# Graph kernel on one core: the router's search spread over the turns of the first sum, and the nodes' rows normalised on ScalarE beside the graph's search

## The chip, the cores and the metric

One NeuronCore of a Trainium2 chip runs the whole program. The metric is the device time of one execution in microseconds. The engines are TensorE (PE in the profile; PEld is its weight load), VectorE (DVE), ScalarE (ACT), GpSimd (POOL) and SyncE (SP). Each runs its own list of instructions, and they wait for one another by semaphores; transfers are issued by SP, or by POOL when the rows to move are chosen by an index.

## The reference

A graph of 3125 nodes with 256 features and 50000 edges passes four layers, each of the form `x = x + layer(layernorm(x))`. Only the first and the edge lists matter here.

```python
w = softmax(raw_weights)                    # 256 numbers
wx = layernorm(x) * w                       # 3125 x 256
for k in (1, 2):                            # two SAGE layers
    agg = segment_sum(h[src], dst)          # 50000 edges
    mean = agg / max(degree, 1)
    h = relu(h @ W_self.T + mean @ W_neigh.T + b) + h     # h = wx at first
x = x + h
```

The second layer (slices), the third (graph attention over the same edges) and the fourth (a router with attention over 32768 other edges, then four experts) follow. So two edge lists have to be sorted by destination: the graph's, before anything can be summed, and the router's, which is wanted only much later.

## The kernel before

Nodes lie in 25 buckets of 128 (T = 26 tiles with a padded one). Edges are put in chunks of 128 that all have their destination in one bucket: 416 chunks for the graph, 288 for the router.

**The search** (class `Finding`, pieces 0 to 5 of `vector`) finds each edge's slot. On VectorE it compares all edges' buckets with 25 numbers in one operation (L336: 125 x 10000 elements for the graph, 128 x 6400 for the router), scans the whole comparison in one operation (L338), takes the counts (L339, L340), works out bases in small steps after two matmuls (L345 to L354), adds a base to each of the 25 buckets' parts (L359, 25 operations) and turns the result to slots (L366 to L382). For the graph the 25 parts are summed on TensorE (L396), for the router by a reduce on VectorE (L368).

**The stages** up to the second layer run one after the other; a `Block` ends with all engines waiting for one another.
1. `find_slots`: the graph's search. SP also issues six loads (x, 3.4 MB, among them) and writes zeros to a table in HBM.
2. `place_edges`: 290 of 400 columns of edges are placed by one-hot matmuls, made by VectorE and ScalarE (L211 to L245); the other 110 by indirect scatters from POOL (L477). Beside them VectorE takes the statistics of one tile of x per turn (L527).
3. `layer_stats` and `weighted_rows`: mean and 1/deviation of the nodes (L542 to L558), softmax of the 256 weights (L570 to L578), then for each of 26 tiles `(x - mean) * w` on VectorE (L582) and the scaling by 1/deviation on ScalarE (L598), and 13 stores of two tiles to HBM from SP (L604).
4. `sage(1)`: a load of its weights (L1452, a block of its own), then `gather_sum`: 26 turns of 16 chunks. POOL gathers the 128 source rows of a chunk from HBM (L771) into a ring of 16 buffers, VectorE makes a one-hot (L781), TensorE multiplies (L852) into one of 4 banks, VectorE adds the bank to the bucket's tile in `acc` (L790). POOL may issue gather k once product k-16 is done. `OwnProducts` makes each tile's own product beside it, one per turn. The router's search runs in the same loop: VectorE leaves the loop after turns 2, 5, 8, 11, 14 and 17 for one piece each. Then `dense` makes the tile products and stores the rows.
5. `sage(2)`: again a load (L1452) and `gather_sum`, now with the router's placing beside it.

Of the kernel before, what the change touches and what calls it, by code (L numbers as in the profile page):

```python
# [15 lines left out]
F32 = mybir.dt.float32  # L16
# [7 lines left out]
P = 128  # L24
# [270 lines left out]
class Finding:  # L295
# [3 lines left out]
    PIECES = 6  # L299

# [12 lines left out]
    def vector(self, dve, v, piece):  # L313
# [4 lines left out]
        oh3, pre3 = (x[:, :].rearrange("p (b j) -> p b j", b=BUCKETS) for x in (oh, pre))  # L318
        if piece == 0:
# [16 lines left out]
            v.do(nv.tensor_tensor(oh3, mid(hi[:, :], BUCKETS), last(c.iota[0:E, 0:BUCKETS], J), ALU.is_equal))  # L336
        if piece == 1:
            v.do(nv.tensor_tensor_scan(pre[:, :], oh[:, :], c.zero[0:E, 0:1].broadcast_to([E, BUCKETS * J]), 0.0, ALU.add, ALU.add))  # L338
            v.do(nv.tensor_copy(tot[0:E, 0, 1:BUCKETS + 1], pre3[:, :, J - 1]))  # L339
            nv.tensor_tensor(tot[0:E, 1, 0:BUCKETS], tot[0:E, 0, 1:BUCKETS + 1], tot[0:E, 0, 0:BUCKETS],  # L340
                             ALU.subtract).then_inc(c.totals.sem, 1)
        if piece == 2:
# [10 lines left out]
            v.do(nv.tensor_tensor(tot[0:E, 6, 0:BUCKETS], tot[0:E, 6, 0:BUCKETS], tot[0:E, 0, 0:BUCKETS], ALU.subtract))  # L353
            v.do(nv.tensor_scalar(tot[0:E, 6, 0:BUCKETS], tot[0:E, 6, 0:BUCKETS], -1.0, None, ALU.add))  # L354
        if piece == 3:
            self.shares_at = v.at + v.n
            for b in range(BUCKETS):
                at = slice(b * J, b * J + J)
                v.did(nv.scalar_tensor_tensor(pre[:, at], pre[:, at], tot[0:E, 6, b:b + 1], oh[:, at], ALU.add, ALU.mult))  # L359
# [51 lines left out]
def finding_tensors(nc, edges, chunks, pre):  # L411

    E, J = edges
    with (
# [4 lines left out]
        nc.sbuf_tensor(f"oh_{chunks}", [E, BUCKETS * J], F16) as oh,  # L419
# [3 lines left out]
        yield di, si, hi, slot, ti, tj, oh, pre, tot, toti, begun  # L423


def find_slots(nc, c, dst, src, placing, out, spots_dram, behind=()):

    with (
        nc.sbuf_tensor("pre", [GRAPH_EDGES[0], BUCKETS * GRAPH_EDGES[1]], F32) as pre,
        finding_tensors(nc, GRAPH_EDGES, GRAPH_CHUNKS, pre[:, :]) as tensors, nc.psum_tensor("found", [P, 2, 512], F32) as found, nc.Block() as block,  # L430
    ):
        finding = Finding(nc, c, placing, out, tensors, found[:, :, :])
        stored_at = c.stored.base

        @block.sync
        def _(sp):
# [6 lines left out]
            for at in range(0, wide, P):  # L443
                n = min(P, wide - at)
                sp.dma_start(cells[:, at:at + n], c.zero[:, 0:n]).then_inc(c.stored.sem, 16)
            sp.wait_ge(c.loaded.sem, finding.loaded_at)
            sp.wait_ge(c.stored.sem, stored_at + 16 * -(-wide // P))
            c.stored.base += 16 * -(-wide // P)

        @block.vector  # L450
        def _(dve):
            v = Steps(dve, c.dve_step)
            for piece in range(Finding.PIECES):
                finding.vector(dve, v, piece)
            v.end()
# [7 lines left out]
        finding.end()  # L463


def place_edges(nc, c, placing, out, spots_dram):

    with (
# [23 lines left out]
        def _(dve):  # L492
            v = Steps(dve, c.dve_step)

            dve.wait_ge(c.opened, 16 * 6)
            with dve.Fori(0, T) as i:
                v.enter(i, 1, T)
                for u in range(n):
                    placing.vector_step(dve, i, n, u)
                v.did(tile_stats(nc, c, i))  # L500
                v.leave()
            with dve.Fori(T, groups) as i:
                for u in range(n):
                    placing.vector_step(dve, i, n, u)
# [55 lines left out]


def weighted_rows(nc, c):

    ready_at, scaled_at, stored_at = c.ready.base, c.scaled.base, c.stored.base
# [2094 lines left out]
```

## Time and profile before

| what | value |
|---|---|
| median of 3 runs | 3457.32 us (3456.56 to 3461.96) |
| profiled execution: its own time | 3462.05 us |
| its span in the profile | 3460.3 us |
| granted TensorE clock, mean | 0.856 of full speed |
| DVE busy | 2433.6 us, 70% |
| POOL busy | 2085.0 us, 60% |
| PE busy | 2578.0 us, 75% |
| ACT busy | 887.9 us, 26% |

The span is that of the hardware's records; 1.75 us of the profiled execution lie around it. Durations are those of the profiled execution. A busy share is a mean over stages with different limits, so the stages of the section before are read one by one.

### The profile page before, as it was taken

What the parts mean: (1) busy time and instruction counts of PE and PEld (TensorE: products, weight loads), DVE (VectorE), ACT (ScalarE), POOL (GpSimd) and SP (SyncE); (2) the same over time, 40 slices, a digit from 0 to 9 for tenths busy, and PEclk for the clock granted to TensorE, in tenths of its full rate; (3) what the DMA queues carried; (4) which work ended last, traced back from release to release, by engine and by line L of the source; (5) the groups of instructions that cost most, each with busy time, mean ns of one, the idle gap of its engine ahead of it and who ended that gap; (6) DMA issues with size and microseconds to landing.
All of it is one profiled execution on the core that took longest, in us unless ns stands there. A gap on an engine that the chain in (4) does not pass through costs nothing. (4 is left out here: it accounts for less than half of the span.)

```text
span 3460.3 us, 54804 instructions
## 1 busy us (share of the span) xinstructions
PE 2578.0 (75%) x11383; PEld 1791.6 (52%) x11384; DVE 2433.6 (70%) x8545; ACT 887.9 (26%) x2541; POOL 2085.0 (60%) x2135
## 2 busy tenths in 40 slices
PE   3954675777677777787877778867878784588888
PEld 1212343445433443533756666655666663577777
DVE  7966656555777777687677777766666666577777
ACT  1961000001333333221223333332111112222224
POOL 1765777774677777100057777755777773277773
PEclk9986777877899999898878888877888886599999
DMA  2004334434333334200034444433433433111133
GB/s 76 1 6 119 91 107 113 133 107 91 105 107 107 106 106 106 38 0 0 14 101 111 110 110 109 110 57 95 107 107 107 108 107 56 35 43 34 26 13 79
DMA packets 125358, 273.48 MB, mean 79 GB/s; under 512 B 41530, under 2 KB 67700, under 8 KB 124660
## 3 DMA queue, kind: packets, MB, share of 16 engines
q0 software_dynamic: 92608, 229.36, 27.3%
q1 hardware_dynamic: 32564, 41.96, 3.6%
q8 instruction: 77, 1.26, 0.2%
q14 instruction: 109, 0.89, 0.1%
HBM read 249.40 MB, written 21.66 MB: 78 GB/s over the span
## 5 line engine op out<-in xcount | busy, mean ns | idle before, releaser
L771 POOL DMA_INDIRECT g<-table_dram,graph_src x832 | 812.0, 976 | 336.0 <-PE sum L852 165.4
L852 PE MATMUL sum<-g,oh 128*128 128x257 f32 x1664 | 651.9, 488 | 361.5 <-DMA g<-table_dram,graph_src 141.7
L1242 PE MATMUL sum<-g,oh 128*128 128x260 f32 (+1 forms) x1664 | 561.2, 496 | 223.0 <-DVE oh L1169 112.2
L852 PEld LDWEIGHTS sum<-g,oh 128*128 128x128 f32 x1664 | 305.4, 223 | 649.3 <-issue 326.4
L790 DVE TENSOR_TENSOR acc<-acc,sum 128x257 f32 x832 | 352.2, 423 | 361.2 <-PE sum L852 323.3
L1242 PEld LDWEIGHTS sum<-g,oh 128*128 128x128 f32 x1664 | 392.3, 247 | 341.3 <-DVE oh L1169 137.0
L1118 POOL DMA_INDIRECT g<-heads_dram,graph_src x416 | 406.2, 976 | 131.3 <-issue 91.7
L1118 POOL DMA_INDIRECT g<-head_dram,graph_src x416 | 403.5, 970 | 131.2 <-issue 96.3
L1137 DVE TENSOR_TENSOR acc<-acc,sum 128x260 f32 (+1 forms) x832 | 352.5, 424 | 31.2 <-PE sum L1242 9.0
L1285 POOL DMA_INDIRECT g<-router_dram,router_src x288 | 272.4, 946 | 99.7 <-issue 79.4
L883 POOL MEMSET weights<- 128x1664 f32 (+2 forms) x3 | 3.2, 1063 | 478.9 <-ACTq L878 452.6
L781 DVE TENSOR_SCALAR oh<-iota,graph_place 128x128 f32<-128x128 f32 x864 | 258.7, 303 | 9.7 <-PEq L1448 9.6
L1218 PEld LDWEIGHTS look<-edm,ohT 128*128 128x128 f32 x1664 | 240.6, 210 | 38.1 <-issue 21.9
L227 ACT ACTIVATE router_left<-router_where,router_field 128x128 f16<-128x128 f16 x474 | 164.2, 393 | 360.5 <-DVE router_where L211 360.4
L1183 ACT COPY ohT<-flip 128x512 f32<-128x512 f32 x208 | 120.3, 579 | 510.1 <-PE flip L1208 509.9
L1128 DVE TENSOR_SCALAR oh<-iota,graph_place 128x128 f32<-128x128 f32 x832 | 246.2, 299 | 3.4 <-PEq L937 3.4
L1153 DVE TENSOR_TENSOR weights<-g,look 128x32 f32<-128x32 f32 (+1 forms) x208 | 36.6, 176 | 293.0 <-DMA g<-head_dram,graph_src 155.8
L1218 PE MATMUL look<-edm,ohT 128*128 x1664 | 219.9, 257 | 8.4 <-ACT ohT L1183 5.0
L477 POOL DMA_INDIRECT spots_dram<-graph_pair,graph_cell x110 | 136.6, 1241 | 107.5 <-issue 107.5
L1194 ACT ACTIVATE g<-g 128x64 f32<-128x64 f32 x416 | 110.7, 336 | 322.8 <-DVE g L1158 322.8
L2206 PE MATMUL hidp<-table,w 128*128 128x256 f32 (+1 forms) x832 | 192.6, 381 | 0.8 <-PEq L1275 0.8
L2220 PE MATMUL eprod<-w,hid 128*128 128x256 f32 x800 | 187.7, 383 | 0.0
(415 smaller groups left out, 4128.2 us busy)
## 6 DMA issues: line engine op xcount, KB each, us to landing
g<-table_dram,graph_src POOLq DMA_INDIRECT x832, 2.8
table_dram<-table SPq DMA_DIRECT2D x26, 260.0 KB, 2.4
x<-in_x SPq DMA_DIRECT2D x2, 3328.0 KB, 13.3
g<-heads_dram,graph_src POOLq DMA_INDIRECT x416, 2.8
g<-head_dram,graph_src POOLq DMA_INDIRECT x416, 2.8
g<-router_dram,router_src POOLq DMA_INDIRECT x288, 2.3
w<-in_w SPq DMA_DIRECT2D x8, 512.0 KB
heads_dram<-table SPq DMA_DIRECT2D x13, 272.0 KB, 2.2
```

Source lines behind the costliest of these rows:

```text
L771: nc.gpsimd.indirect_dma_start(out=g[:, k % RING, :], out_offset=None, in_=c.dram, in_offset=bass.IndirectOffsetOnAxis(ap=slots.src[:, k:k ...
L781: nv.tensor_scalar(oh[:, u, :], c.iota[:, 0:P], slots.place[:, bass.ds(k, 1)], None, ALU.is_equal).then_inc(c.onehots.sem, 1)
L790: nv.tensor_tensor(at, at, total[:, u % 4, 0:W], ALU.add).then_inc(c.added.sem, 1)
L852: nc.tensor.matmul(total[:, u % 4, 0:W], oh[:, u, :], g[:, u, 0:W], start=True, stop=True).then_inc(c.summed.sem, 1)
L1118: nc.gpsimd.indirect_dma_start(out=g[:, k % RING, :], out_offset=None, in_=dram, in_offset=bass.IndirectOffsetOnAxis(ap=slots.src[:, k:k + ...
L1128: nv.tensor_scalar(oh[:, k % RING, :], c.iota[:, 0:P], slots.place[:, k:k + 1], None, ALU.is_equal).then_inc(c.onehots.sem, 1)
L1137: nv.tensor_tensor(at, at, total[:, k % QUAD, 0:W], ALU.add).then_inc(c.added.sem, 1)
L1218: ins = nc.tensor.matmul(look[:, q % banks, u, 0:2 * heads], oht[:, q % 2, u, :], flat(c.edm[:, bass.ds(tiles[u], 1), 0:2 * heads]), start ...
L1242: nc.tensor.matmul(total[:, u, 0:W], oh[:, k % RING, :], g[:, k % RING, 0:W], start=True, stop=True).then_inc(c.summed.sem, 1)
L1285: nc.gpsimd.indirect_dma_start(out=g[:, k % RING, :], out_offset=None, in_=dram, in_offset=bass.IndirectOffsetOnAxis(ap=slots.src[:, k:k + ...
L2206: ins = self.nc.tensor.matmul(self.hidp[:, half % 3, hb % 2, 0:cols], self.w1[:, e % 2, k, hb * P:(hb + 1) * P], self.xt[:, k, pair * 2 * ...
L2220: ins = self.nc.tensor.matmul(self.prod[:, d % 2, 0:D], self.hid[:, n % 2, hb, u * P:(u + 1) * P], self.w2[:, e % 2, hb, :], start=(hb == ...
```

## The change

The graph's and the router's searches no longer make one comparison and one scan of all 25 buckets. A function `count` compares and scans one bucket, a function `share` adds its base. In the graph's search they are called 25 times in a row. In the first sum five of either are done inside each of ten turns (1 to 5 for `count`, 8 to 12 for `share`), after the one-hots of steps 1, 4, 7, 10 and 13; the short pieces in between are done after turns 0, 5, 7, 12 (two pieces) and 15. A scan that starts anew in each bucket makes one subtraction of the counts and one of the bases fall away.

The nodes' rows move out of stage 3, which is gone, into `find_slots`. ScalarE takes each tile's sum and its sum of squares (26 activations each with a running sum), the softmax's exponentials, the square root, and then normalises the 26 tiles; POOL works out the negated means and fills the table's last columns; SP stores the rows behind its loads. The rows in HBM are no longer multiplied by the softmax. It goes into the four blocks of the first SAGE layer's weights instead (by feature, on ScalarE), and VectorE multiplies each tile of the table by it in the first sum, one tile per turn, since the residual needs it. Both SAGE layers' weights are loaded in `find_slots` with the rest, so the two loading blocks are gone. The statistics of x are gone from `place_edges`.

```diff
@@ Finding
-            v.do(nv.tensor_tensor(oh3, mid(hi[:, :], BUCKETS), last(c.iota[0:E, 0:BUCKETS], J), ALU.is_equal))
         if piece == 1:
-            v.do(nv.tensor_tensor_scan(pre[:, :], oh[:, :], c.zero[0:E, 0:1].broadcast_to([E, BUCKETS * J]), 0.0, ALU.add, ALU.add))
-            v.do(nv.tensor_copy(tot[0:E, 0, 1:BUCKETS + 1], pre3[:, :, J - 1]))
-            nv.tensor_tensor(tot[0:E, 1, 0:BUCKETS], tot[0:E, 0, 1:BUCKETS + 1], tot[0:E, 0, 0:BUCKETS],
-                             ALU.subtract).then_inc(c.totals.sem, 1)
+            nv.tensor_copy(tot[0:E, 1, 0:BUCKETS], pre3[:, :, J - 1]).then_inc(c.totals.sem, 1)
...
+    def count(self, v, b):
+
+        nv, c, E, J = self.nc.vector, self.c, self.placing.E, self.placing.J
+        at = bass.ds(b * J, J)
+        v.do(nv.tensor_scalar(self.oh[:, at], self.hi[:, :], c.iota[0:E, bass.ds(b, 1)], None, ALU.is_equal))
+        v.did(nv.tensor_tensor_scan(self.pre[:, at], self.oh[:, at], c.zero[0:E, 0:1].broadcast_to([E, J]), 0.0, ALU.add, ALU.add))
+
+    def share(self, v, b):
+
+        J = self.placing.J
+        at = bass.ds(b * J, J)
+        v.did(self.nc.vector.scalar_tensor_tensor(self.pre[:, at], self.pre[:, at], self.tot[0:self.placing.E, 6, bass.ds(b, 1)],
+                                                  self.oh[:, at], ALU.add, ALU.mult))
@@ find_slots
+                if piece == 1:
+                    for b in range(BUCKETS):
+                        finding.count(v, b)
+                        if b == BUCKETS // 2:
+                            dve.wait_ge(c.opened, 16 * n)
+                            v.do(nv.tensor_reduce(m[:, 0:1], row(c.rows, "raw"), AX.X, ALU.max))
+                            v.did(nv.tensor_scalar(m[:, 1:2], m[:, 0:1], -1.0, None, ALU.mult))
+                            c.negated = v.at + v.n
+                    v.wait()
+                if piece == 3:
+                    finding.shares_at = v.at + v.n
+                    for b in range(BUCKETS):
+                        finding.share(v, b)
+                    dve.wait_ge(c.act_step.sem, c.rooted)
+                    v.did(nv.reciprocal(m[:, 3:4], m[:, 2:3]))
+                    v.do(nv.reciprocal(rstd, square))
+                    v.did(nv.tensor_tensor(shift, away, rstd, ALU.mult))
+                    c.normal = v.at + v.n
+                    v.did(nv.tensor_scalar(wf[:, :], wf[:, :], m[:, 3:4], None, ALU.mult))
+                    v.did(nv.tensor_scalar(c.w_soft[:, :], c.w_soft[:, :], m[:, 3:4], None, ALU.mult))
+                    c.softened = v.at + v.n
...
+            act.wait_ge(c.opened, 16 * n)
+            for t in range(T):
+                ins = nc.scalar.activation(rows(t), c.x[:, t, :], ACT.Identity, accum_out=total[:, t:t + 1])
+            a.did(ins)
+            act.wait_ge(c.pool_step.sem, c.centred)
+            for t in range(T):
+                ins = nc.scalar.activation(rows(t), c.x[:, t, :], ACT.Square, bias=away[:, t:t + 1], accum_out=square[:, t:t + 1])
+            a.do(ins)
+            act.wait_ge(c.dve_step.sem, c.negated)
+            a.did(nc.scalar.activation(c.w_soft[:, :], row(c.rows, "raw"), ACT.Exp, bias=m[:, 1:2], accum_out=m[:, 2:3]))
+            a.did(nc.scalar.activation(wf[:, :], c.feat[:, 6:8], ACT.Exp, bias=m[:, 1:2]))
+            a.did(nc.scalar.activation(square, square, ACT.Sqrt, bias=c.eps[:, 0:1], scale=1.0 / D))
+            act.wait_ge(c.dve_step.sem, c.normal)
+            for t in range(T):
+                nc.scalar.activation(rows(t), c.x[:, t, :], ACT.Identity, scale=rstd[:, t:t + 1], bias=shift[:, t:t + 1]).then_inc(c.scaled.sem, 1)
+            act.wait_ge(c.dve_step.sem, c.softened)
+            for h in range(4):
+                a.did(nc.scalar.activation(c.sw[0][:, h, :], c.sw[0][:, h, :], ACT.Identity, scale=wf[:, h % 2:h % 2 + 1]))
...
+            pool.wait_ge(c.act_step.sem, c.summed_rows)
+            p.did(nc.gpsimd.tensor_scalar(away, total, -1.0 / D, None, ALU.mult))
+            p.do(nc.gpsimd.memset(c.table[:, :, D:SUM_ROW], 0.0))
+            p.did(nc.gpsimd.memset(c.table[:, :, D:D + 1], 1.0))
...
+            sp.wait_ge(c.pool_step.sem, c.tailed)
+            for i in range(T // 2):
+                sp.wait_ge(c.scaled.sem, scaled_at + 2 * i + 2)
+                sp.dma_start(c.dram.rearrange("(t p) f -> p t f", p=P)[:, 2 * i:2 * i + 2, :],
+                             c.table[:, 2 * i:2 * i + 2, 0:SUM_ROW]).then_inc(c.stored.sem, 16)
+            c.stored.base = stored_at + 16 * (-(-wide // P) + T // 2)
+            sp.wait_ge(c.stored.sem, c.stored.base)
@@ gather_sum
-            cuts = [0] + ([2 + 3 * piece for piece in range(Finding.PIECES)] if finding else []) + [turns]
+            cuts = [0, 1, 6, 8, 13, 13, 16, turns] if finding else [0, turns]
...
+                            if u % 3 == 1 and u // 3 < each:
+                                if piece == 1:
+                                    finding.count(v, (i - lo) * each + u // 3)
+                                else:
+                                    finding.share(v, (i - lo) * each + u // 3)
@@ OwnProducts.step
+        if part == "vector" and u == 5 and not self.residual:
+
+            eng.wait_ge(c.rows_in.sem, self.rows_at + i + 1)
+            rows = flat(c.table[:, bass.ds(i, 1), 0:D])
+            nc.vector.tensor_tensor(rows, rows, c.w_soft[:, :], ALU.mult)
@@ sort_and_sage
-    layer_stats(nc, c)
-    weighted_rows(nc, c)
```

## Rows read from the trace of the kernel before

**Rows 1.** Windows by stage: busy us (instructions) by engine, PE clock, DMA share, GB/s
```profile
0.00:74.66 74.66, 21.55 (x56) 11.53 (x57) 56.02 (x73) 1.49 (x2) 2.27 (x10) 1.00 0.24 88
74.66:255.25 180.59, 142.60 (x584) 38.07 (x584) 153.12 (x644) 152.58 (x523) 136.56 (x110) 0.92 0.08 4
255.25:281.65 26.40, 0.00 (x0) 0.00 (x0) 14.34 (x44) 14.82 (x32) 0.00 (x1) 0.50 0.47 151
281.65:824.90 543.25, 380.91 (x978) 205.38 (x978) 323.54 (x918) 19.79 (x51) 417.09 (x415) 0.74 0.40 108
```

**Rows 2.** Line L477, the scatters of the placing
```profile
L477 POOL DMA_INDIRECT spots_dram<-graph_pair,graph_cell x110: 1182/1217/1380, 75.5 to 248.2; - x110
```

**Rows 3.** Line L771: the gathers of the first sum, then of the second
```profile
L771 POOL DMA_INDIRECT g<-table_dram,graph_src x416: 942/946/13474, 281.6 to 825.2; - x139
...
L771 POOL DMA_INDIRECT g<-table_dram,graph_src x416: 942/946/1022, 877.1 to 1396.4; - x139
```

**Rows 4.** Timeline of POOL in the first sum: start us, us, operation
```profile
329.30 7.42 POOL L771 DMA_INDIRECT g<-table_dram,graph_src  x1 [0.30 <-issue]
...
392.06 13.47 POOL L771 DMA_INDIRECT g<-table_dram,graph_src  x1 [0.30 <-issue]
...
529.11 5.63 POOL L771 DMA_INDIRECT g<-table_dram,graph_src  x1 [0.30 <-PE sum L852]
```

**Rows 5.** Timeline of DVE in the same stretches; line L359
```profile
329.07 6.82 DVE L336 TENSOR_TENSOR oh<-hi,iota 128x6400 f16<-128x6400 f32 x1
...
391.30 13.49 DVE L338 TENSOR_TENSOR_SCAN x<-oh,zero 128x6400 f32<-128x6400 f16 x1
...
L359 DVE SCALAR_TENSOR_TENSOR x<-x,tot,oh x25: 471/472/477, 523.9 to 533.5; 128x256 f32<-128x256 f32 x25
...
589.29 10.88 DVE L368 TENSOR_REDUCE slot<-x 128x256 f32<-128x6400 f32 x1
```

**Rows 6.** Timeline of DVE in the graph search
```profile
16.15 10.58 DVE L336 TENSOR_TENSOR oh<-hi,iota 125x10000 f16<-125x10000 f32 x1
26.76 20.99 DVE L338 TENSOR_TENSOR_SCAN pre<-oh,zero 125x10000 f32<-125x10000 f16 x1
...
65.36 0.42 DVE L362 TENSOR_SCALAR begun<-iota,tot 25x416 f32<-25x416 f32 x1
```

**Rows 7.** Window of the graph search after 30 us
```profile
7.00:30.00 23.00, 0.00 (x0) 0.00 (x0) 17.98 (x15) 0.00 (x0) 0.00 (x0) 1.00 0.77 285
30.00:75.00 45.00, 21.85 (x58) 11.65 (x58) 36.74 (x49) 0.00 (x0) 0.00 (x0) 0.99 0.00 0
```

**Rows 8.** Timeline of ACT elsewhere: activations with a running sum
```profile
2308.21 0.42 ACT L1687 ACTIVATE folded<-folded 128x256 f32<-128x256 f32 x1 [8.99 <-POOL table L1672]
...
2308.62 0.40 ACT L1687 ACTIVATE folded<-folded 128x256 f32<-128x256 f32 x1
```

**Rows 9.** Timeline between the placing and the first gather
```profile
262.28 11.76 SPq L604 DMA_DIRECT2D table_dram<-table  x13
276.86 0.36 SPq L1452 DMA_DIRECT2D sw<-in_sage  x1
...
280.93 1.79 DVE L781 TENSOR_SCALAR oh<-iota,graph_place 128x128 f32<-128x128 f32 x8 [9.62 <-PEq L1448]
...
281.65 1.03 POOL L771 DMA_INDIRECT g<-table_dram,graph_src  x1 [32.27 <-POOLq L1448]
```

**Rows 10.** Timeline of the load ahead of the second sum
```profile
872.55 0.35 SPq L1452 DMA_DIRECT2D sw<-in_sage  x1
876.46 0.26 DVE L211 TENSOR_SCALAR router_where<-iota,router_spot 128x128 f16<-128x128 f16 x1 [6.58 <-PEq L1448]
```

**Rows 11.** Line L1507; timelines of DVE and POOL around 1900 us
```profile
L1507 DVE TENSOR_TENSOR x<-x,table x26: 418/419/422, 894.9 to 1390.9; - x26
...
1900.44 1.09 DVE L1167 TENSOR_TENSOR g<-g 128x256 f32<-128x256 f32 x3
...
1901.21 1.14 POOL L1118 DMA_INDIRECT g<-heads_dram,graph_src  x1 [0.30 <-issue]
```

More of the change, by code:

```diff
@@ L410, in finding_tensors @@
 @contextmanager
-def finding_tensors(nc, edges, chunks, pre):
+def finding_tensors(nc, edges, chunks, pre, spare=None):
     E, J = edges
@@ L422, in finding_tensors, with find_slots @@
     ):
-        yield di, si, hi, slot, ti, tj, oh, pre, tot, toti, begun
-def find_slots(nc, c, dst, src, placing, out, spots_dram, behind=()):
+        yield di, si, hi, slot, ti, tj, oh[:, :] if spare is None else spare, pre, tot, toti, begun
+def find_slots(nc, c, dst, src, placing, out, spots_dram, behind):
+    n = len(behind)
+    E, J = GRAPH_EDGES
+    spare = c.acc[0:E, :, :].rearrange("p t f -> p (t f)")[:, 0:BUCKETS * J // 2].bitcast(F16)
+    scaled_at, stored_at = c.scaled.base, c.stored.base
@@ L431, in find_slots, with _ @@
     ):
         finding = Finding(nc, c, placing, out, tensors, found[:, :, :])
-        stored_at = c.stored.base
+        total, away, square, shift, rstd = (c.bn[:, :, k] for k in range(5))
+        acted, pooled = c.act_step.base, c.pool_step.base
+        c.summed_rows, c.squared, c.rooted, c.centred = acted + 1, acted + 2, acted + 5, pooled + 1
+        @block.vector
+        def _(dve):
+            v = Steps(dve, c.dve_step)
+            nv = nc.vector
+            for piece in range(Finding.PIECES):
+                if piece == 1:
[19 more added lines that the diff above has]
+                    c.softened = v.at + v.n
+                finding.vector(dve, v, piece)
+            v.end()
@@ new lines, in _ @@
+        @block.scalar
+        def _(act):
+            a = Steps(act, c.act_step)
+            rows = lambda t: c.table[:, t, 0:D]
+            act.wait_ge(c.opened, 16 * n)
[16 more added lines that the diff above has]
+                a.did(nc.scalar.activation(c.sw[0][:, h, :], c.sw[0][:, h, :], ACT.Identity, scale=wf[:, h % 2:h % 2 + 1]))
+            a.end()
@@ L443, in _ @@
             for at in range(0, wide, P):
-                n = min(P, wide - at)
-                sp.dma_start(cells[:, at:at + n], c.zero[:, 0:n]).then_inc(c.stored.sem, 16)
+                sp.dma_start(cells[:, at:min(at + P, wide)], c.zero[:, 0:min(P, wide - at)]).then_inc(c.stored.sem, 16)
             sp.wait_ge(c.loaded.sem, finding.loaded_at)
[L447 to L455, printed above, removed]
+            sp.wait_ge(c.pool_step.sem, c.tailed)
[5 more added lines that the diff above has]
+            sp.wait_ge(c.stored.sem, c.stored.base)
         @block.tensor
@@ L493, in _ @@
             v = Steps(dve, c.dve_step)
[L495 to L502, printed above, removed]
+            with dve.Fori(0, groups) as i:
                 for u in range(n):
@@ L2605, in graph_kernel @@
     c.dram = nc.dram_tensor("table_dram", (T * P, SUM_ROW), F32).ap()
-    sort_and_sage(nc, c, ins, slots, rslots)
+    c.table = nc.alloc_sbuf_tensor("table", [P, T, ROW], F32)
+    c.acc = nc.alloc_sbuf_tensor("acc", [P, T, SUM_ROW], F32)
+    with (
+        nc.sbuf_tensor("sw0", [P, 4, D], F32) as sw0, nc.sbuf_tensor("sw1", [P, 4, D], F32) as sw1, nc.sbuf_tensor("w_soft", [P, D], F32) as w_soft,
+    ):
+        c.sw, c.w_soft = (sw0, sw1), w_soft
+        sort_and_sage(nc, c, ins, slots, rslots)
     slice_layer(nc, c, ins)
```

105 lines of the change are left out of this document (35 added, 70 removed).

## The prediction, made before the changed kernel ran

> **What bounds the kernel now.** I read the busy time by stage first [rows 1]. Four stages are touched. In the graph's search (0 to 74.66 us) VectorE is the worker, 56.0 of 74.7 us, and ScalarE all but idle (1.49 us). In the placing (to 255.25 us) VectorE and ScalarE are both busy for some 153 of 180.6 us, but the stage ends with POOL: the last of 110 scatters starts at 248.2 us [rows 2], long after the last product. The next stretch (to 281.65 us) is a chain of statistics, softmax, rows, stores and a load of weights; TensorE does nothing in it. The first sum takes 543.25 us.
>
> The sum's own view is the line of the gathers [rows 3]. In the second sum 416 gathers go from 877.1 to 1396.4 us, 519.3 / 415 = 1.25 us from one to the next, and the longest takes 1.022 us: POOL issues without a break and sets the pace. In the first sum the same 416 go from 281.6 to 825.2 us, 543.6 us, and the longest took 13.474 us. So the first sum loses 24.3 us to the second, and it loses them inside POOL's instructions. The timeline says where [rows 4]: gathers of 7.42, 13.47 and 5.63 us where 0.95 is usual, 6.5 + 12.5 + 4.7 = 23.7 us too much. VectorE's timeline lies under them [rows 5]: the comparison of 6400 (6.82 us), the scan of 6400 (13.49 us) and the 25 bases. All three read two operands from SBUF. The reduce over 6400 takes 10.88 us, reads one, and no gather is stretched there. So not VectorE's absence from the adds is the cost (the ring of 16 covers it: 16 x 1.25 = 20 us), but that a gather which begins under such an operation ends 0.8 us behind it (329.07 + 6.82 = 335.89; the gather ends at 336.72).
>
> **The change part by part.**
>
> *The first stage.* The comparison and the scan take 10.58 + 20.99 = 31.6 us [rows 6]. From the scans of 10000 and 6400 (20.99 and 13.49 us, [rows 5, 6]) an element costs (20.99 - 13.49) / 3600 = 2.08 ns and an instruction 0.16 us; a scan of 400 takes 0.99. A comparison of 416 with a per-partition number takes 0.42 us [rows 6]. The scan waits for its comparison, and the next comparison may overlap the scan's end by 0.08: 0.42 + 0.03 + 0.91 = 1.36 us a bucket, 34.0 us for 25. With the maximum of the weights (0.5 us) and one small step less in either of two places (0.2 each), VectorE is 2.5 us later at the bases, which would end near 65.0 + 2.5 = 67.5 us (the step after them starts at 65.36, [rows 6]).
>
> ScalarE meanwhile: nothing moves after 30 us, and the loads run at 285 GB/s [rows 7]; 1.05 MB more takes 3.7 us, so x and the rest are in by about 31 us. An activation of 256 with a running sum starts 0.41 us after the one before [rows 8]: 26 take 10.7 us, two passes 21.4, with table loads and roots (some 4 us) done near 57 us. VectorE wants them at 67.5: ScalarE's two passes are hidden under the search, with 10 us to spare. Without that cover they would cost their 21.4 us. Three small operations (0.6 us) give `normal` near 68.1 us; ScalarE's first pair is ready near 68.9. From the first store to the instruction behind the next barrier it was 276.86 - 262.28 = 14.6 us before [rows 9]; ScalarE may now run ahead, but 3.4 MB take their time, so I use 14.2. The stage ends at 83.1 us in place of 74.66: **+8.5 us**. The slots themselves are ready near 77 us and no longer end it. Behind SP's stores nothing is queued that anyone wants; ScalarE's four scalings of the weights (1.6 us) end near 79 us, under the stores.
>
> *The placing.* It loses 26 statistics of VectorE. POOL ends it, with scatters of 1.182 to 1.380 us, median 1.217 [rows 2]. If the longer ones come from VectorE, at most 110 x (136.56 / 110 - 1.182) = 6.5 us are to be had [rows 1]; the stage's other work doesn't bear on its end. I take 1 us, of 0 to 6.5: **-1.0**.
>
> *The chain between.* The sum's first VectorE work started at 280.93 us and its first gather at 281.65 [rows 9], 0.72 us apart. Now the sum's block follows the placing, so VectorE starts at 255.25 and POOL at 255.97 us (before the other shifts): **-25.7 us**. The second load was issued at 872.55 us, and its successor's first work began at 876.46 [rows 10]: **-3.9 us**.
>
> *The first sum.* The 24.3 us of stretched gathers go. In their place come 25 scans of 256, 0.16 + 256 x 2.08 ns = 0.69 us each, 25 bases of 0.47 us [rows 5] and 26 products of a tile with the weights, of the kind of L1507 (0.42 us, [rows 11]), all with two operands in SBUF. What does a short one cost POOL? L1507 stands 26 times in the second sum, where no gather is longer than 1.022 us: nothing [rows 3, 11]. Three in a row (1.09 us from 1900.44) stretched the gather of 1901.21 to 1.14 us, by 0.19; they end at 1901.53, and the gather 0.82 us behind them. So a gather wants what the operation holds about 0.13 us after its own start, and loses what is then left of the operation. A scan of 0.69 us that falls anywhere in a period of 1.25 us meets that moment with 0.69 / 1.25 and then costs 0.35 us on average: 0.19 us, 4.8 us for 25. For the 51 shorter ones the same rule gives 0.07 to 0.09 us each, 4 us, and L1507's row says nothing; I take half, 1.8. Bounds: 0, and 25 x 0.57 + 4 = 18.3 us if each scan begins right behind a gather's start. Sum: -24.3 + 6.6 = **-17.7**.
>
> Does VectorE keep up? It is busy for 323.5 us of the first sum [rows 1]; the comparison, the scan, the bases (10 us) and the reduce are 41 of them [rows 5]. The other 282 make 10.9 us a turn. Five counts of about 0.97 us and a weighting of 0.4 bring that to 16.2, below POOL's 20. The pause after turn 12 holds the end of piece 3 and piece 4 with its reduce of 10.88 us, about 1 us more than piece 4 alone, under which no gather was stretched; the ring covers it.
>
> A rule on this stands beside the rows. The trace has two-operand operations stretching gathers to 13.47 us [rows 4, 5]. The Trainium skill, page "SBUF — State Buffer", section "Who interferes with whom", says that a VectorE instruction with two SBUF inputs contends with a GpSimd instruction that reads SBUF, and that the loser is blocked for the whole instruction; it adds an older probe in which tensor_tensor did not stall DMA. The long rows agree with the first and not with the probe; the short rows [rows 11] have not shown a full block. By the probe the first sum would gain nothing from the cut, and the total would be 3440 us in place of 3422 for the profiled execution; by a full block each time, see the third rival.
>
> **Sum**: 8.5 - 1.0 - 25.7 - 17.7 - 3.9 = -39.8 us. From the profiled execution's 3462.05 us that gives 3422.3. It stands 4.7 us above the median of the three runs (3457.32), so the runs' median becomes 3417.5, say **3417 us**. A change of 0.2%, 7 us, is about what a measurement of this kernel can tell from none.
>
> **Rivals.**
>
> *Each scan hits a gather.* VectorE's work hangs on the products, these on the gathers, so the phase need not be random. The scans then cost 14.3 and the rest 4: 18.3 in place of 6.6. Against it: the gap between a gather and its add isn't constant. Time 3429 us.
>
> *ScalarE's passes come late.* POOL has to work out the negated means while VectorE issues scans without a pause, as in L359's 25, where a gather was held for 4.7 us. If it gets its turn only after the bases, at 67.5 us, ScalarE's second pass (10.7 us) and the exponentials and roots (3.2) follow: `normal` comes at 82, 14 us later, and with it the stores and the stage. For it: both operations of a bucket follow within 0.03 us. Against it: the small steps between the counts and the bases wait for TensorE, and leave POOL gaps. 3417.5 + 14 = 3431.5 us.
>
> *Every two-operand operation blocks a gather for its whole length.* 25 x 0.69 + 25 x 0.47 + 26 x 0.42 = 39.9 us in place of 6.6: 3451 us. This is the lock that the Trainium skill's page "SBUF — State Buffer" describes ("Who interferes with whom"). L1507's 26 free ones speak against it [rows 3, 11].
>
> *Slower: a gather that has lost stays blocked until VectorE pauses.* The 5.63 us gather lay through a dozen bases [rows 4, 5], so handing over between two operations isn't sure. If VectorE pauses about once in three chunks, that is once in 3 x 10.9 / 16 = 2 us. With 50 counts and bases that makes 100 us in place of 6.6, 3511 us. It decides from (39.8 + 6.6) / 76 = 0.61 us per two-operand operation on. Against it: the gather of 1901.21 was let through at once.
>
> *More comes back.* The collisions are free (-6.6) and the placing gives its 5.5 more: 3405.
>
> **Chances.** Forecast as worked out, 3409 to 3424: 0.61. Each scan hits: 0.15. ScalarE late: 0.08. Whole-length blocks: 0.06. Slower: 0.03. More comes back: 0.07. The range 3407 to 3433 holds the first three and a part of the last. Faster by over 0.2% (below 3450): 0.93; within it: 0.04 (most of the whole-length case); slower: 0.03.
>
> **What the changed profile would show.** Right: the rows' stores in the first stage, which ends near 83 us with SP; its `normal` not later than 70 us; the first gather 0.7 us behind the placing's end, near 263 us; no gather of the first sum above 1.7 us, their span 526 us; the scans' stretches of gathers, 0 to 0.57 us each; no load before the second sum. Wrong: ScalarE's squares starting after 60 us; the first sum above 535 us; turns 1 to 5 or 8 to 12 with VectorE never idle; a longer placing; a change in the layers behind, which none of this touches.

## The result and the profile after

| | before | after |
|---|---|---|
| median | 3459.64 us (3456.56 to 3465.66, 4 runs) | 3416.47 us (3414.95 to 3417.69, 4 runs) |
| profiled execution: own time, span | 3462.05, 3460.3 us | 3414.95, 3412.9 us |

The ratio is 0.9872, 95% interval 0.986 to 0.9885: 1.3% faster, 43 us, where 40 were forecast. The forecast time was 3417 us. The stages of the changed kernel, as [rows 1] has them for the kernel before, and the second sum behind them (us of the stretch, busy us and instructions of PE, PEld, DVE, ACT and POOL, clock, DMA share, GB/s):

```profile
0.00:83.47 83.47, 20.90 (x57) 11.30 (x59) 58.42 (x126) 41.74 (x141) 2.88 (x13) 0.97 0.37 133
83.47:264.00 180.53, 142.50 (x584) 37.70 (x584) 151.42 (x618) 152.51 (x522) 136.49 (x110) 0.93 0.08 4
264.00:788.50 524.50, 381.25 (x978) 202.33 (x978) 332.76 (x995) 20.20 (x52) 397.33 (x416) 0.76 0.42 112
788.50:836.40 47.90, 38.87 (x174) 30.14 (x174) 33.52 (x99) 10.00 (x28) 0.51 (x2) 0.85 0.36 85
836.40:1357.00 520.60, 373.60 (x1487) 205.88 (x1488) 385.50 (x1430) 175.97 (x520) 394.03 (x416) 0.97 0.40 105
```

The first stage is 8.8 us longer (74.66 before), the placing the same, the stretch of 26.4 us between the placing and the sum is gone, and the first sum is some 20 us shorter. VectorE works in it more than before (332.8 for 323.5 us) and POOL less (397.3 for 417.1): what was saved is time inside POOL's instructions. The lines of the scatters and of the gathers of both sums, for [rows 2, 3]:

```profile
L555 POOL DMA_INDIRECT spots_dram<-graph_pair,graph_cell x110: 1182/1216/1415, 84.3 to 256.9; - x110
...
L793 POOL DMA_INDIRECT g<-table_dram,graph_src x416: 942/946/1398, 264.7 to 788.0; - x139
...
L793 POOL DMA_INDIRECT g<-table_dram,graph_src x416: 942/946/1047, 836.4 to 1355.9; - x139
```

From first to last gather the first sum now takes 523.3 us, 543.5 before; its longest gather 1.398 us in place of 13.474. The second takes 519.5, so the first is 3.8 us longer than the second, by the collisions left in it. The first stage in the timeline, for [rows 6, 8, 9] (start, us, operation):

```profile
17.43 0.40 DVE L381 TENSOR_SCALAR acc<-hi,iota 125x400 f16<-125x400 f32 x1
17.87 0.99 DVE L382 TENSOR_TENSOR_SCAN pre<-acc,zero 125x400 f32<-125x400 f16 x1
18.78 0.40 DVE L381 TENSOR_SCALAR acc<-hi,iota 125x400 f16<-125x400 f32 x1
...
29.34 0.42 ACT L487 ACTIVATE table<-x 128x256 f32<-128x256 f32 x1 [23.82 <-DMA sw<-in_sage]
...
40.28 0.51 ACT L491 ACTIVATE table<-x,bn 128x256 f32<-128x256 f32 x1 [0.47 <-POOL bn L509]
...
55.30 0.34 ACT L496 ACTIVATE bn<-bn,eps 128x26 f32<-128x26 f32 x1
...
67.58 0.21 DVE L473 TENSOR_TENSOR bn<-bn 128x26 f32<-128x26 f32 x1
...
67.82 12.88 ACT L499 ACTIVATE table<-x,bn 128x256 f32<-128x256 f32 x26 [12.18 <-DVE bn L473]
...
69.02 12.07 SPq L529 DMA_DIRECT2D table_dram<-table  x13
...
75.36 0.57 DVE L375 TENSOR_SCALAR graph_tile<-found 1x416 int32<-1x416 f32 x1
...
83.47 0.85 PE L235 MATMUL grid<-zero 125*128 125x416 f16 x2 [9.41 <-PEq L444]
```

A bucket costs 18.78 - 17.43 = 1.35 us. ScalarE starts when the last load lands (29.34), has its roots at 55.64 and then waits 12.18 us for VectorE, which comes from the bases: VectorE's search covers ScalarE's two passes whole. VectorE has the slots at 75.93; ScalarE's 26 scalings and SP's 13 stores run on, and the next block starts at 83.47. Then the placing's last scatter and the first gather, with nothing of the rows between:

```profile
256.94 1.19 POOL L555 DMA_INDIRECT spots_dram<-graph_pair,graph_cell  x1 [0.30 <-issue]
259.47 0.33 SPq L562 DMA_DIRECT2D written<-spots_dram  x1
...
264.74 1.10 POOL L793 DMA_INDIRECT g<-table_dram,graph_src  x1 [6.61 <-POOLq L548]
```

And a small scan that meets a gather, POOL first and then VectorE:

```profile
301.60 1.40 POOL L793 DMA_INDIRECT g<-table_dram,graph_src  x1 [0.30 <-PE sum L883]
...
301.56 0.69 DVE L382 TENSOR_TENSOR_SCAN x<-oh,zero 128x256 f32 x1
```

The scan ends at 302.25 and the gather at 303.00, 0.75 behind: the gather has lost 0.45 us. By the prediction's rule from [rows 11] it wants the operands' way 0.13 us after its start, at 301.73, when 0.52 us of the scan were left, so it lost about what was left. In all the traces here, a gather of more than 1.1 us ends 0.75 to 0.76 us behind a scan, or 0.81 to 0.83 behind another operation with two operands (in a heap of bases, behind the last of them).

### The profile page after: what moved, and what is told of

It is laid out like the page before. It is cut to its first block and busy times, and to the rows that moved or that the text cites. A ratio compares the mean times of both kernels' runs of the same rounds, so it can differ in the third digit from the quotient of the medians.

```text
span 3412.9 us, 54770 instructions
## 1 busy us (share of the span) xinstructions
PE 2576.7 (76%) x11383; PEld 1789.2 (52%) x11384; DVE 2428.3 (71%) x8604; ACT 911.6 (27%) x2648; POOL 2062.4 (60%) x2138
## 5 line engine op out<-in xcount | busy, mean ns | idle before, releaser
L793 POOL DMA_INDIRECT g<-table_dram,graph_src x832 | 791.9, 952 | 306.8 <-PE sum L883 164.8
L883 PEld LDWEIGHTS sum<-g,oh 128*128 128x128 f32 x1664 | 299.4, 220 | 612.9 <-issue 296.5
L1273 PEld LDWEIGHTS sum<-g,oh 128*128 128x128 f32 x1664 | 390.6, 246 | 336.7 <-DVE oh L1200 135.2
```

The costliest lines, as they stand in the source:

```text
L793: nc.gpsimd.indirect_dma_start(out=g[:, k % RING, :], out_offset=None, in_=c.dram, in_offset=bass.IndirectOffsetOnAxis(ap=slots.src[:, k:k ...
L883: nc.tensor.matmul(total[:, u % 4, 0:W], oh[:, u, :], g[:, u, 0:W], start=True, stop=True).then_inc(c.summed.sem, 1)
L1273: nc.tensor.matmul(total[:, u, 0:W], oh[:, k % RING, :], g[:, k % RING, 0:W], start=True, stop=True).then_inc(c.summed.sem, 1)
```

## The experiments

"Front" below is the start of the second sum's last gather, the last point to which an edit reaches: 1396.4 us before, 1355.9 and 1355.1 in two profiles of the changed kernel (mean 1355.5). Times that were taken on another chip than the changed kernel's are set against its mean ratio, 0.9868, times that chip's median of before (3463.95 or 3465.51). The intervals of the ratios are 0.0013 to 0.0017 either way, 4.5 to 6 us.

**The search's part alone.** The kernel before with the small comparisons, scans and spread bases; rows, loads and weights as before.

```
-            v.do(nv.tensor_tensor(oh3, mid(hi[:, :], BUCKETS), last(c.iota[0:E, 0:BUCKETS], J), ALU.is_equal))
...
+                    for b in range(BUCKETS):
+                        finding.count(v, b)
...
+                            if u % 3 == 1 and u // 3 < each:
+                                if piece == 1:
+                                    finding.count(v, (i - lo) * each + u // 3)
+                                else:
+                                    finding.share(v, (i - lo) * each + u // 3)
```

> The kernel before with only the search changed: counts and bases by single buckets, in the first sum spread over ten turns; statistics, softmax, rows and both weight loads stay where they were. Theory (the gathers of the first sum were stretched by VectorE's long operations with two SBUF operands): the first sum loses 20 us, as in the changed kernel; the graph's search is VectorE's alone and gets 2 us longer. Together -18 us against the kernel before, and the longest gather of the first sum is below 1.8 us. Rival (the first sum's gain comes from the rows, the weights or the layout in SBUF that the other part brings): less than -10 us.

Measured: 3443.51 us, ratio 0.9942 (0.9928 to 0.9955), -20.4 us; front -19.9. That is well beyond the rival's -10. Its gathers of the first sum show where it comes from:

```profile
L786 POOL DMA_INDIRECT g<-table_dram,graph_src x416: 942/946/1390, 282.8 to 804.1; - x139
```

521.3 us in place of 543.5.

**The other part alone**: rows, loads and weights moved, the comparison and the scan whole, the bases in one pause.

> The changed kernel with the old search: one comparison and one scan over all buckets for both edge lists, bases in one pause, at the old turns. Rows, softmax and weight loads stay as changed. Theory: first stage +6.5 us against the kernel before (its search is 2 us shorter than the changed one, the stores end the stage), chain between -25.7, second load -3.6, first sum as before with gathers of 7.4, 13.5 and 5.6 us and 1 us more for the 26 weightings. Together -22 us against the kernel before. Rival (the untouched layers behind also got faster by some 3 to 7 us because tiles lie elsewhere): -26 to -30 us, with the second sum's start 22 us earlier and the end more.

Measured: 3441.25 us, ratio 0.9934 (0.992 to 0.9947), -22.7 us; front -19.9. The long gathers are back:

```profile
L800 POOL DMA_INDIRECT g<-table_dram,graph_src x416: 942/946/13495, 263.5 to 808.8; - x139
```

The rival, faster layers behind because tiles lie elsewhere, asked for -26 to -30 us and was not seen. The two parts add to -43.1, against -43.2 and -48.0 in the two measurements of the changed kernel: they hardly touch each other.

**The router's comparison and scan whole again**, all else as changed (the last line of the diff is the second of two runs: there the scan's zero operand lies in PSUM, a column of `grid`). The router's bases stay spread over turns 8 to 12 in both:

```
+            if self.whole:
+                v.do(nv.tensor_tensor(oh3, mid(hi[:, :], BUCKETS), last(c.iota[0:E, 0:BUCKETS], J), ALU.is_equal))
+        if piece == 1 and self.whole:
+            v.do(nv.tensor_tensor_scan(pre[:, :], oh[:, :], c.zero[0:E, 0:1].broadcast_to([E, BUCKETS * J]), 0.0, ALU.add, ALU.add))
...
+            v.do(nv.tensor_tensor_scan(pre[:, :], oh[:, :], self.zeros[0:E, :].broadcast_to([E, BUCKETS * J]), 0.0, ALU.add, ALU.add))
```

> The changed kernel, but the router's comparison (6400) and scan (6400) are whole again, in the pauses after turns 0 and 5; its bases stay spread over turns 8 to 12 and the graph's search by buckets. Theory: two gathers of about 7.4 and 13.5 us come back, 19 us, and the small collisions of turns 1 to 5 go, 2.6 us: +16 us against the changed kernel, 3433 us. Rival (what matters is that the search is cut up at all, anywhere): the spread bases keep half of the gain, +8 us.

> As the kernel with the whole comparison and scan, but the scan's second operand, the zero, lies in PSUM, so that the scan reads one operand from SBUF; same length, same place, same pause. Theory (the second SBUF operand is what a gather waits for): the scan still takes 13.5 us, but the gather under it keeps 0.95 us; the comparison's 7.4 us gather stays: -12 us against that kernel, 3421 us. Rival (VectorE's absence from the adds, or any long VectorE operation, holds POOL): no difference.

Measured: 3438.61 us (0.9926, 0.9913 to 0.994), 20.4 above the changed kernel's mean ratio, front +18.7; and 3427.14 us (0.9895, 0.988 to 0.991) with the operand in PSUM, -11.5 us against the first, front -14.1. POOL and VectorE in the first:

```profile
396.39 13.43 POOL L804 DMA_INDIRECT g<-table_dram,graph_src  x1 [0.30 <-PE sum L894]
...
395.59 13.48 DVE L341 TENSOR_TENSOR_SCAN x<-oh,zero 128x6400 f32<-128x6400 f16 x1
```

and in the second, the comparison and then the scan:

```profile
292.48 7.10 POOL L805 DMA_INDIRECT g<-table_dram,graph_src  x1 [0.30 <-issue]
...
291.93 6.83 DVE L339 TENSOR_TENSOR oh<-hi,iota 128x6400 f16<-128x6400 f32 x1
...
395.06 0.95 POOL L805 DMA_INDIRECT g<-table_dram,graph_src  x1 [0.30 <-PE sum L897]
396.31 0.95 POOL L805 DMA_INDIRECT g<-table_dram,graph_src  x1 [0.30 <-issue]
...
394.30 13.48 DVE L341 TENSOR_TENSOR_SCAN x<-oh,grid 128x6400 f32<-128x6400 f16 x1
```

The same scan, as long, and POOL goes on at 1.25 us under it. So it is not the operation's length or VectorE's absence from the adds that costs, but the second operand in SBUF. The comparison, with both operands there, still holds a gather for 7.10 us. The Trainium skill, page "SBUF — State Buffer", section "Who interferes with whom", puts the contention on a VectorE instruction with two SBUF inputs against a GpSimd instruction that reads SBUF; this pair of kernels agrees (13.43 against 0.95 us). Its older probe, in which tensor_tensor did not stall DMA, isn't borne out for the issue of indirect gathers (7.10 us).

**The changed kernel again**, beside the next three on one chip:

> The changed kernel itself, for comparison on this chip with the three that follow. 43 us below the kernel before, 1.2 to 1.3%. What the untouched layers behind the second sum's last gather take shows how far two executions differ there: the two traces so far differ by 6.9 us in it, which I take for chance; if the change caused it, this run lies again 5 to 7 us below the kernel before in that part.

Measured: 3412.24 us, ratio 0.9864 (0.9848 to 0.9881), -48.0 us.

**All counts in one pause, all bases in another**, not over ten turns:

```
-                        each = Finding.EACH if finding and piece in (1, 3) else 0
+                        each = 0
...
+                    v.wait()
+                    for b in range(BUCKETS if piece in (1, 3) else 0):
+                        finding.count(v, b) if piece == 1 else finding.share(v, b)
```

> The changed kernel with the router's 25 counts made in one pause after turn 5 and its 25 bases in one pause after turn 12; the operations are the same small ones. Theory (a gather waits for one operation, not for VectorE to be free): gathers get through between the small scans and stay below 1.8 us; the pause of 25 x 0.95 = 24 us for the counts is 3 to 5 us longer than the ring of 16 gathers covers, the bases with piece 4 (25 us) likewise: +5 to +10 us against the changed kernel, with POOL waiting for products, not inside a gather. Rival (cutting up helps only when spread over turns; in a heap the small ones starve POOL like a long one): gathers of over 4 us and +15 us or more.

Measured: 3426.27 us (0.9903, 0.9886 to 0.9919), +14.0; front +11.4. POOL at the end of the counts' pause, then in the bases' pause, and the bases:

```profile
411.25 1.32 POOL L793 DMA_INDIRECT g<-table_dram,graph_src  x1 [0.30 <-issue]
412.88 0.98 POOL L793 DMA_INDIRECT g<-table_dram,graph_src  x1 [0.30 <-issue]
417.46 0.94 POOL L793 DMA_INDIRECT g<-table_dram,graph_src  x1 [3.61 <-PE sum L886]
...
539.16 1.22 POOL L793 DMA_INDIRECT g<-table_dram,graph_src  x1 [0.30 <-issue]
540.68 6.42 POOL L793 DMA_INDIRECT g<-table_dram,graph_src  x1 [0.30 <-issue]
547.41 0.95 POOL L793 DMA_INDIRECT g<-table_dram,graph_src  x1 [0.30 <-issue]
...
536.30 9.98 DVE L388 SCALAR_TENSOR_TENSOR x<-x,tot,oh 128x256 f32<-128x256 f32 x25
```

Two costs come back. The counts' pause outlasts the ring: POOL waits 3.61 us for a place. Among the counts, where every other operation has one tensor operand, each gather is let through (0.97 and 1.33 us by turns). Among the bases, two-operand operations without a gap, three gathers that start under them pass and the fourth takes 6.42 us and ends 0.82 us behind the last of them (546.28). The expectation that none would be long was wrong there: the [rows 4] gather of 5.63 us is this case, and so is one of 7.61 us in the kernel with the other part alone, whose bases stand in one pause too. Why three got through and the fourth did not is open. The two pauses differ in more than the one-operand operations (a count's scan is longer than a base), and no run separates that. The spreading is worth 11 to 14 us, about a quarter to a third of the whole gain.

**The small scans' zero operand in PSUM**, in the changed kernel:

```
-        v.did(nv.tensor_tensor_scan(self.pre[:, at], self.oh[:, at], c.zero[0:E, 0:1].broadcast_to([E, J]), 0.0, ALU.add, ALU.add))
...
+        v.did(nv.tensor_tensor_scan(self.pre[:, at], self.oh[:, at], zeros[0:E, :].broadcast_to([E, J]), 0.0, ALU.add, ALU.add))
...
+            finding.zeros = grid[:, 1, 0:1]
```

> The changed kernel with the zero operand of the router's 25 small scans in PSUM. Theory: turns 1 to 5, which take 102.6 us now and 100.1 without collisions, lose their stretched gathers: the first sum -2 us, its longest gather falls from 1.4 to about 1.3 us (bases and weightings still read two operands from SBUF). Rival (those turns are slower because VectorE is late with the adds): no difference.

Measured: 3412.29 us (0.9864, 0.9848 to 0.9881), no difference in time. The profile tells more. The gathers of the changed kernel on the same chip, then of this one:

```profile
L793 POOL DMA_INDIRECT g<-table_dram,graph_src x416: 942/946/1395, 264.8 to 787.2; - x139
...
L795 POOL DMA_INDIRECT g<-table_dram,graph_src x416: 942/946/1092, 264.9 to 785.3; - x139
```

The first sum took 520.4 us for 522.4, and its longest gather 1.092 us for 1.395. So in that pair the 25 scans cost 2 us together, and the longest stretches were theirs. Two microseconds is not their fixed price: with the same scans in the same turns, and the zero in SBUF, the first sum took 522.4 to 525.7 us in six profiles (the changed kernel twice, and the runs on `normal`, 100 columns, the delay and the missing cover), and 520.4 and 520.8 in the two with the zero in PSUM. The scans thus cost 2 to 5 us, by how many of them a gather happens to meet.

**`normal` after the eighth base.** The three operations on which ScalarE's row scalings wait, and the two weight scalings, stand between the bases.

```
                     for b in range(BUCKETS):
+                        if b == 8:
+                            dve.wait_ge(c.act_step.sem, c.rooted)
+                            v.did(nv.reciprocal(m[:, 3:4], m[:, 2:3]))
...
                         finding.share(v, b)
```

> The changed kernel with the reciprocals, the shift and the softmax's two scalings done after the 8th of the graph's 25 bases in place of behind them all. Theory (the first stage ends with SP's stores, 14 us behind them and waiting for ScalarE's rows; the slots are ready 7 us earlier): rows start near 58 us in place of 67.8, the stores end near 73, and the slots, 1 us later than now at 77 us, end the stage: -6 us against the changed kernel, 3410. Rival (the transfers, not the rows' start, or ScalarE's weights, set the end): below -2 us.

Measured: 3409.82 us (0.9854, 0.9837 to 0.987), -2.4, where 6 were expected. In its profile

```profile
58.63 12.90 ACT L500 ACTIVATE table<-x,bn 128x256 f32<-128x256 f32 x26 [2.90 <-DVE bn L473]
...
59.83 12.09 SPq L530 DMA_DIRECT2D table_dram<-table  x13
```

the stores come 9.2 us earlier, the next block 7.5 (75.96), and the front 6.6. The time shows less than the front, within the intervals, so by the time alone this run decides nothing; the trace has the expected shift.

**100 columns written by POOL, not 110** (`WRITTEN = 100`), in the changed kernel, and **all three additions**:

> The changed kernel with 100 of the graph's columns written by POOL in place of 110, and so 10 more placed through ScalarE and TensorE. In the trace of the changed kernel the placing runs from 84.3 us to a last scatter at 256.9 us, 110 scatters at 1.57 us each. Theory: POOL's scatters alone end the stage. Ten fewer take 15.7 us off, the ten more columns add 10 x 0.53 = 5.3 us to the other engines' some 153 us, which is then near 158 and just below POOL's 157 + 5 us of landing and reading back: the stage shrinks by 11 to 15 us, the time by as much. Rival: ScalarE and TensorE are in truth as long as POOL (their wait is not seen), and the stage becomes no shorter or longer by up to 5 us.

> The changed kernel with three additions: the reciprocals, the shift and the scalings of the weights after the eighth base, not after the 25th; the zero operand of the router's small scans in PSUM; 100 columns written by POOL in place of 110. If they add: first stage 7.5 us shorter, placing 11 to 15 us, first sum 2 us, so the second sum begins 20 to 24 us earlier than in the changed kernel (836 us). The time then is 20 to 24 us lower, give or take 5 for the layers behind, which have differed by up to 10 us between kernels that leave them untouched. Rival: the gains overlap, and less than 15 us is seen at the start of the second sum.

Measured: 3407.28 us (0.9833, 0.982 to 0.9847), 12.5 below the changed kernel, front -13.0; and 3402.37 us (0.9816, 0.9802 to 0.9829), 17.4 below it, front -22.6. The placing with 100 columns:

```profile
242.85 1.19 POOL L555 DMA_INDIRECT spots_dram<-graph_pair,graph_cell  x1 [0.30 <-issue]
...
244.29 0.59 DVE L254 CAST gi<-grid 128x416 int32<-128x416 f32 x1 [4.58 <-PE grid L235]
...
245.46 0.33 SPq L562 DMA_DIRECT2D written<-spots_dram  x1
...
248.71 0.59 DVE L263 TENSOR_TENSOR graph_src<-graph_src,written 128x416 int32<-128x416 int32 x1 [1.96 <-DMA written<-spots_dram]
```

and the last step in the changed kernel, with 110 columns:

```profile
262.65 0.59 DVE L263 TENSOR_TENSOR graph_src<-graph_src,written 128x416 int32<-128x416 int32 x1 [21.98 <-DMA written<-spots_dram]
```

The wait for POOL's scatters at the end of the stage was 21.98 us and is 1.96 with ten columns fewer. So POOL did end the stage, and now the two sides are nearly level: by an estimate, moving one more column would use up the rest (172.6 us for 109 steps is 1.58 us off POOL's side; some 153 us for 290 columns is 0.53 on the other's). Fewer than 100 were not tried. From the first scatter to the first gather the placing lost 15.0 us; 1.0 of it went in a longer first stage and 1.2 between the sums. The last kernel is the fastest of all; in its trace the gains add (second sum from 813.40, 22.6 us before the mean of the two changed profiles). Its time shows 17, less than the 20 to 24 expected but within the 5 us allowed for the layers behind.

**A pure delay**, three memsets of 5.7 us at the end of VectorE's first stage:

> The changed kernel with three more memsets of the sum's accumulator (5.7 us each) at the end of VectorE's part of the first stage: the computation is the same, and all that follows starts later by 3 x 5.7 + 75.9 - 83.3 = 9.7 us. It asks whether the layers behind the second sum, which no edit touched and which took 2054.6 to 2065.6 us in the kernels so far, follow the time at which they start. Theory: their length hangs on when they start, so it differs here from the changed kernel's 2057.0 (2054.6 in its second profile) by 3 us or more, and the time by 6 us or by 13 or more. Rival: it doesn't; their length stays within 2 us of 2056, and the time rises by 9.7 us, within 2.

Measured: 3433.87 us (0.9902, 0.9887 to 0.9917), +14.1.

```profile
77.46 5.69 DVE L480 MEMSET acc<- 128x6760 f32 x1 [1.36 <-issue]
84.62 5.69 DVE L480 MEMSET acc<- 128x6760 f32 x1 [1.47 <-issue]
91.79 5.69 DVE L480 MEMSET acc<- 128x6760 f32 x1 [1.47 <-issue]
```

The memsets, each waiting for the one before, started 7.16 us apart, so the delay was not 9.7 but 14.6 us at the first scatter (98.9), and 14.9 at the front. A rise of 13 us or more was to speak for the theory, but only with a delay of 9.7; a rise of 14.1 is the true delay, within the interval. So nothing here shows that the layers behind depend on when they start, and a dependence of more than some 5 us is ruled out for this shift. In its profile they took 2066.2 us, outside the rival's 2056 within 2. But the three other kernels on that chip, which did not have the delay, have 2062.3, 2069.3 and 2063.6 us; the 2056 rests on profiles that were not all taken on it.

**Nothing over ScalarE's two passes**: they wait for the 25 bases.

```
             act.wait_ge(c.opened, 16 * n)
+            act.wait_ge(c.dve_step.sem, c.based)
```

> The changed kernel with ScalarE's two passes over the nodes' rows held back until VectorE has issued the 25 bases, so that nothing lies over them. Theory, by the prediction's sentence on the cover: they then cost their own length. From the trace of the changed kernel that is 10.4 us for the running sums, 0.4 for POOL, 12.8 for the squares, 3.1 for exponentials, table load and roots: the scalings of the rows begin at 67.3 + 26.7 = 94 us in place of 67.8, the stage ends 26 us later, and the time rises by 26 us. The prediction had 21.4 for the passes alone, and would give about 25 with the rest. Rival: part of it is hidden anyway, since the slots' last pieces take until 76 us and the stores overlap; then less than 20 us.

Measured: 3450.44 us (0.9951, 0.9937 to 0.9964), +30.6; front +29.5.

```profile
67.17 0.42 ACT L489 ACTIVATE table<-x 128x256 f32<-128x256 f32 x1 [61.65 <-DVE pre L388]
...
94.14 12.88 ACT L501 ACTIVATE table<-x,bn 128x256 f32<-128x256 f32 x26 [0.69 <-DVE bn L474]
...
L795 POOL DMA_INDIRECT g<-table_dram,graph_src x416: 942/946/1394, 291.6 to 817.3; - x139
```

The row scalings begin 26.3 us later (67.82), as worked out from the profile after; nothing else hides the passes. The 3 us more at the front arose in the first sum, which took 525.7 us for 523.3 and 522.4. Its code is that of the changed kernel, but nine of its gathers were stretched to 1.38 to 1.39 us under scans, four and three in the two changed profiles. So the cover itself is worth some 26 us of the change's gain, and the other 3 are what another phase of scans and gathers cost.

## Where the prediction was right, and where it missed

- **First stage**, +8.5: measured +8.8. Period of a bucket 1.35 us (1.36), `normal` done at 67.8 (68.1), first store 69.02 (68.9), store to next block 14.45 (14.2). Loads landed at 29.3 (31). ScalarE's second pass took 0.49 us a tile, not 0.41. The row scalings, which like it take an operand for each partition, go at 0.50 (12.88 / 26), so that operand is the likely cause; no run sets it apart. It went into the 12 us of slack.
- **Placing**, -1.0: this step missed, measured 0. First to last scatter took 172.6 us in both kernels, and the longest scatter rose from 1.380 to 1.415 us though 26 statistics of VectorE were gone. The stretch of some scatters is not theirs; what it is stays open. What shortens the placing is fewer scatters.
- **Chain between**, -25.7: from the last scatter to the first gather 33.5 us before and 7.8 after, -25.7.
- **First sum**, -17.7: measured -20.2. The removed part is right (the long gathers are gone, and the whole comparison and scan bring gathers of 7.10 and 13.43 us back). The added part, 6.6, was 3.8, and 2.9 in the second profile. The scans had 4.8 of it and took about 2 in these two profiles, but up to 5 in the run without cover, with the same code. So the price of one meeting is right, and 4.8 lies inside what was seen; the number of meetings hangs on the phase of the two engines, which the prediction took as random and which no run set on purpose. Its smaller term takes half of 4 us as 1.8; half is 2.0. The weightings, to which it gave next to nothing by L1507's row, stretched gathers as well, to 1.22 us at most.
- **Second load**, -3.9: 51.9 us between the sums before, 48.3 after, -3.6.
- **Sum**, -39.8 to the start of the second sum's work: 877.1 before, 836.4 after, -40.7. The medians moved by 43.2 and, in the second measurement, by 48.0. The rest, 2.5 and 7 us, lies in layers that no edit touched. The first is within the interval of its ratio (4.5 us), the second just outside (5.7). The profiles say the same: these layers took 2063.8 us before and 2057.0 after. A change in them was one of the prediction's own signs of being wrong, and it showed; its cause is open. The delay found no sign that it is the time at which they start.
- **The time**, 3417: measured 3416.5. That it fits within 1 us is luck. The kernel before came out 2.3 us slower than the three runs from which the forecast was reckoned, the gain was 3.4 us larger, and the second measurement has a gain of 48. What the prediction earned is the path and terms that each hold within 2.5 us.

The rivals. *Each scan hits*: no, 3.8 us in all where it had 18.3, though single scans do (301.60); the run without cover came nearest, with its first sum 5.9 us longer than its second. *ScalarE late*: no, POOL had the negated means within 0.5 us of ScalarE's first pass (40.28 waits 0.47 us for it). *Whole-length blocks*: no, 3.8 us and not 39.9; the loser waits for what is left of the running operation, which for the long ones is nearly the whole. The prediction took the lock of the Trainium skill's page "SBUF — State Buffer", section "Who interferes with whom", as such a charge of the whole length; what the page states is that whoever issues first has the shared pair of ports for its whole instruction while the other blocks, and the waits seen here, which all end 0.75 to 0.83 us behind the operation, agree with that. *Slower*: not in the changed kernel, but its mechanism is real: bases without a gap held a gather for 6.42 us when put in one pause. *More comes back*: no for the placing, half for the collisions.

## What to carry to other kernels

Where POOL issues indirect DMAs without a break, look for VectorE operations with two operands in SBUF and for gathers that end about 0.8 us behind them: cut such an operation into pieces that leave gaps, or put one operand in PSUM, before asking whether VectorE has time. Work that was a stage of its own cost little under a search that leaves its engine idle (the first stage grew by 8.8 us, the stretch of 26.4 us went), but the same work without its cover cost 26 us more, so the cover belongs in the sum. And when a stage is ended by one engine's count of instructions (110 scatters, one each 1.58 us on average), move the count until the other side is level.

## What was not expected of the hardware

- A broadcast zero operand moved from SBUF to PSUM changed nothing in the scan's own time (13.48 us both) and took 11.5 us off the kernel, as that run expected.
- Two-operand operations back to back let three gathers pass and held the fourth for 6.42 us; in the pause of the counts, where a one-operand operation stands between two scans, no gather took more than 1.33 us.
- The same 25 scans and the same gathers cost the first sum 2 us in one kernel and 5 in another, by the phase in which the two engines met.
- Memsets of 5.69 us on VectorE, each waiting for the one before, started 7.16 us apart.
- The untouched layers took 2054.6 to 2069.3 us from one profiled execution to another, at mean granted clocks of 0.856 to 0.864. Part of that goes with the chip: 2054.6 to 2060.0 us in the four kernels on one, 2062.8 to 2065.6 and 2062.3 to 2069.3 on the two others. So a few microseconds in one profile against another, of another chip above all, say nothing of an edit; the medians followed the front within about 5 us in every experiment, the changed kernel's second measurement aside (7).
